# One written order for the work of an early-fusion block, and a position-weight product with swapped operands

## What was changed

The rules of `plan_items` are replaced by a written list, `ORDER`, which all engines follow. The list says for each item which engine empties it (`>V`, `>A`), and it has places of their own for the exponentials (`exp`), the reciprocals (`recip`) and the parts of the second layer norm (`moments`, `root`, `norm`). Its lines are stretches of one tiling of TensorE, by turns the full array and strips of 32 columns. Scores come up to two groups of four further ahead of the transposes. Five idle matmuls in the opening go. The position-weight product had the query weights as the stationary operand (16 matmuls of 18 columns each by the profile's records); now `gpos`, padded to 32 columns, is stationary, four matmuls of 193 columns fill four strips (`waT`), and two full transposes follow (`wa`). The mask comes from memory as bf16 words, so the cast on ScalarE goes and its transfer halves. GpSimd, not VectorE, does one rounding of the patch weights in the opening.

```diff
-BURST = 6
-WARM = {("peak",): 12, ("posg",): 4, ("tok", 1): 4, ("xnT", 0): 2, ("vt", 0): 2, ("xnT", 1): 4, ("vt", 1): 1}
+WARM = {("peak",): 12, ("posg",): 4, ("tok", 1): 4, ("xnT", 0): 2, ("vt", 0): 2}
...
-def plan_items(B, H, PAIRS, CHUNKS, HID, VH, LAG):
...
-    fill = [("k", 0, 0), ("k", 0, 1)]
-    fill += [(kind, 0, p) for p in range(2, PAIRS) for kind in "qk"]
-    order = band_order(CHUNKS)
-    for n, c in enumerate(order):
-        if n % BURST == 0:
-            for it in fill[0:2]:
-                add(*it)
-            fill = fill[2:]
-        add("T", 0, c)
-    def bands(a, z):
-        return [("T", 1, c) for c in order[a:z]]
-    filler = {0: [("aT", 3), ("aT", 4), ("q", 1, 0), ("k", 1, 0)], 1: bands(0, 4),
-              2: bands(4, 8) + [("q", 1, 1)], 3: [("k", 1, 1)] + bands(8, 10), 4: bands(10, 14), 5: bands(14, 18),
-              6: [("v", 3, 0)], 7: [("v", 4, 0)], 8: [("q", 1, 2)], 10: [("k", 1, 2)], 12: [("q", 1, 3)],
-              14: [("k", 1, 3)]}
-    G = B * per
-    early = {per + LAG + 8: ("y", 1), per + LAG + 9: ("y", 2), G + LAG - 3: ("x2T", 1), G + LAG - 2: ("x2T", 2)}
-    engines = {"y": "V", "x2T": "A", "f1": "A", "f2": "V"}
-    ready = []
-    for g in range(G + LAG):
-        if g < G and tiles[g % per][0] == 2:
-            add("s", g, eng="V")
-        elif g < G and tiles[g % per][1] % 4 == 0:
-            for q in range(4):
-                add("s", g + q, eng="V")
-        for it in filler.get(g, []):
-            add(*it)
-        if g >= LAG:
-            b, n = divmod(g - LAG, per)
-            t, h = tiles[n]
-            add("x", g - LAG)
-            if t < 2 and h % 4 == 3:
-                add("xt", b, h // 4, t)
-            if ready and ready[0][0] <= g:
-                nth = ready.pop(0)[1]
-                for c in range(3):
-                    add("o", nth, c)
-            if t == 2:
-                ready.append((g + O_FIRST, b * H // 4 + h))
-        if g in early:
-            add(*early[g], eng=engines[early[g][0]])
-    f1 = [("f1", 0, m) for m in range(HID)]
-    tail = []
-    for _, nth in ready:
-        tail += [f1.pop(0), f1.pop(0)] + [("o", nth, c) for c in range(3)] + [f1.pop(0), f1.pop(0)]
-    tail += [("y", 0), ("y", 3), ("y", 4)] + f1
-    tail += [("f2", 1), ("x2T", 3), ("x2T", 4), ("x2T", 0), ("f2", 2)]
-    tail += [("f1", 1, m) for m in range(HID)] + [("f2", 3), ("f2", 0), ("f2", 4)]
-    for it in tail:
-        add(*it, eng=engines.get(it[0]))
-    return items
+ORDER = """
+    peak>V posg>A tok:1>V tok:2>V xnT:0>A
+    vt:0>A vt:1>A waT>A
+    xnT:1>A tok:3>V tok:4>V xnT:2>A wa>A q:0.3>V v:1.1>V v:2.1>V norm:3.4 k:0.2>A k:0.3>A
+    aT:1>A ta>V aT:2>V
+    k:0.1>A xnT:3>A k:0.0>A xnT:4>A
+    T:0.0>V T:0.6>A T:0.14>A T:0.12>V T:0.1>A T:0.4>V T:0.5>A T:0.2>V T:0.3>A aT:0>A T:0.7>V T:0.10>A T:0.8>A
+    q:0.0>V v:4.1>V v:3.1>V q:0.1>A
+    T:0.17>A T:0.11>V T:0.9>V s:0>V s:1>V T:0.13>A aT:4>A aT:3>A exp:0 T:0.15>V T:0.16>V s:2>V s:3>V
+    k:1.1>V q:1.0>A k:1.0>A
+    T:1.0>V T:1.5>A exp:1 recip:0 exp:2 exp:3 T:1.11>V T:1.4>V s:4>V s:5>V s:6>V s:7>V T:1.2>A recip:1 T:1.7>V
+        exp:4 T:1.13>V
+    q:0.2>A recip:2 recip:3 exp:5 v:2.0>V exp:6 recip:4
+    T:1.16>A T:1.6>A T:1.15>V T:1.1>A
+    s:17>V exp:7 s:8>V
+    T:1.12>A recip:5 T:1.8>V T:1.14>A recip:6 T:1.9>A recip:7 s:9>V s:10>V exp:8 T:1.10>A s:11>V s:12>V T:1.3>A
+        s:13>V s:14>V s:15>V s:16>V
+    x:3>V exp:9 exp:10 exp:11 x:6>V exp:12 recip:8 v:4.0>A exp:13 q:1.1>A x:4>A recip:9 q:1.3>A exp:14 recip:10
+        x:5>V xt:0.0.0>A v:3.0>A recip:11 k:1.3>V recip:12 xt:0.0.1>V recip:13 exp:15 x:7>V recip:14 exp:16
+        exp:17 recip:15
+    T:1.17>A s:18>V s:19>V s:20>V s:21>V exp:18 s:24>V s:25>V exp:19 s:22>V s:23>V recip:16
+    x:8>A q:1.2>V exp:20 x:14>V exp:21 exp:22 x:12>A exp:23 recip:17 x:2>V recip:18 recip:19 recip:20 k:1.2>A
+        recip:21 v:1.0>A x:0>A x:16>V x:13>A recip:22 x:15>V
+    s:26>V s:35>V
+    x:11>A xt:0.1.0>V x:10>A recip:23 x:1>A exp:24 exp:25 exp:26 x:9>A x:17>A xt:0.1.1>A recip:24
+    s:27>V s:28>V o:0.0>V o:0.1>A o:0.2>V exp:27 s:29>V s:30>V recip:25 recip:26 exp:28 recip:27 s:31>V s:32>V
+        recip:28 o:1.0>A o:1.1>A o:1.2>V s:33>V s:34>V exp:29 exp:30
+    x:22>A xt:1.0.0>V recip:29 x:24>V y:2>V exp:31 recip:30 x:26>A exp:32 xt:1.0.1>V recip:31 x:20>V recip:32
+        x:28>V x:21>V exp:33 x:18>A x:23>A x:25>V x:19>A recip:33 y:1>V exp:34 moments:1.2 recip:34 root:1.2
+        exp:35 norm:1.2 x:32>A x:27>A x:29>A
+    o:2.0>A o:2.1>A o:2.2>A
+    x:30>A x:34>A x2T:1>A recip:35 x2T:2>A x:35>V xt:1.1.1>V x:31>V x:33>A xt:1.1.0>V f1:0.0>A f1:0.2>A
+    o:3.0>A o:3.1>V o:3.2>V
+    f1:0.5>A
+    y:0>V
+    y:3>V y:4>V f1:0.1>A moments:3.4.0 root:3.4.0 f1:0.4>A f1:0.3>A norm:3.4.0 f2:1>V x2T:3>A x2T:0>A x2T:4>A
+        f2:2>V f1:1.3>A f1:1.5>A f1:1.0>A f1:1.2>A f1:1.1>A f1:1.4>A
+    f2:0>V
+    f2:4>V f2:3>V
+"""
...
+def read_order(text):
+    steps = []
+    for word in text.split():
+        name, _, eng = word.partition(">")
+        kind, _, digits = name.partition(":")
+        key = tuple(int(d) for d in digits.split(".")) if digits else ()
+        steps.append((kind, key, eng))
+    return steps
...
-    items = plan_items(B, H, PAIRS, CHUNKS, HID, VH, LAG)
+    assert NP == 2 * TP and NT == 32 and U * H == 128 and STRIP * H == 32 and SPLIT * NB <= NS and PAIRS == 4 and H % 4 == 0 and B == 2
+    order = read_order(ORDER)
+    items = [step for step in order if step[2]]
+    at = iter(range(len(items)))
+    steps = [(kind, key, eng, next(at) if eng else None) for kind, key, eng in order]
...
-            sp.dma_start(maskf, bucket_mask[:, 0:REL + TREL]).then_inc(ld["mask"], 16)
-            sp.dma_start(own[:], bucket_mask[:, REL + TREL:]).then_inc(ld["own"], 16)
+            sp.dma_start(mask_words[:], bucket_mask).then_inc(ld["mask"], 16)
+            sp.dma_start(own[:], own_rows).then_inc(ld["own"], 16)
...
-            for nth in range(4):
+            root(0)
+            pool.wait_ge(scale_found, 2)
+            nc.gpsimd.tensor_scalar(wf, wf, scales[0:KP, 5:6], ROUND, ALU.mult, ALU.add).then_inc(w_rounded, 1)
+            for nth in (1, 2, 3):
...
-            for i, (kind, key, eng) in enumerate(items):
-                bank = psum[:, i % 8, :]
-                if kind == "s":
+            for kind, key, eng, i in steps:
+                if kind == "exp":
...
-                    src = bank[:, 0:KT * H * NB].rearrange("p (k f) -> p k f", k=KT)
-                    nc.scalar.activation(wv_s[0:KP, :, HDV:], src[0:KP], ACT.Copy, scale=DK ** -0.5)
-                    last = nc.scalar.copy(wv_s[BIAS:BIAS + 1, 0, HDV:], src[BIAS:BIAS + 1, 0, :])
+                    src = bank[:, 0:KT * 128].rearrange("p (k a f) -> p k a f", k=KT, a=PAIRS)[:, :, :, 0:2 * NB]
+                    for k, rows in enumerate((KP + 1, KP)):
+                        last = nc.scalar.copy(wv_s[0:rows, k, HDV:].rearrange("p (a f) -> p a f", a=PAIRS),
+                                              src[0:rows, k])
+                elif kind == "waT":
+                    nc.scalar.activation(waT_s[:, 0:KP], bank[:, 0:KP], ACT.Copy, scale=DK ** -0.5)
+                    nc.scalar.copy(waT_s[:, KP:KP + 1], bank[:, KP:KP + 1])
+                    last = nc.scalar.activation(waT_s[:, KP + 1:], bank[:, KP + 1:D + 1], ACT.Copy, scale=DK ** -0.5)
...
-                if (kind, *key) == ("xnT", NTILES - 1):
-                    act.wait_ge(ld["mask"], 16)
-                    nc.scalar.copy(mask[:], maskf).then_inc(mask_cast, 1)
...
+                if kind == "recip":
+                    g = key[0]
+                    dve.wait_ge(exp_done, g + 1)
+                    nc.vector.reciprocal(rsum[:, g:g + 1], esum[:, g:g + 1]).then_inc(recip_done, 1)
+                elif kind == "moments":
+                    for n in key:
+                        wait_emptied(dve, "y", n)
+                    moments(key)
+                elif kind == "norm":
+                    normalise(3 if key == (3, 4) else 4 if key == (1, 2) else 5, key)
...
-                    divide_round(1)
-                    clip(0)
-                    clip(1)
+                    clip_image(0)
+                    dve.wait_ge(w_rounded, 1)
+                    clip(w8, w_low)
...
                     wait_emptied(dve, "tok", key[0])
-                    moments((key[0],))
-                    if key[0] == 2:
+                    if key[0] == 1:
+                        moments((1,))
+                    else:
+                        gathered = gather((2,))
                         normalise(1, (1,))
-                        divide_round(2)
-                        clip(2)
+                        moments((2,), gathered)
+                        divide_round(1)
...
+                    wait_emptied(pe, "waT")
+                    for k, dims in enumerate((slice(0, KP + 1), slice(KP + 1, D + 1))):
```

(120 more changed lines are left out.)

## What the kernel has to compute

```python
h = fake_quant(patches of x) @ fake_quant(tok_w) + tok_b      # 2 x 256 image tokens, width 192
h = concat(h, txt)                                            # + 2 x 32 text tokens: N = 288
# attention on layernorm(h), 8 heads, DK = 64, DV = 96
q, k, v = x @ Wq / 8, x @ Wk, x @ Wv
content = (q + content_bias) @ k.T
pos     = relative_shift((q + pos_bias) @ (central_mask(n) @ Wpos).T)
h = h + softmax(content + pos) @ v @ Wout + bout
h = h + gelu(layernorm(h) @ w_in + b_in) @ w_out              # hidden width 768
```

## Where the time went without the edit

| | |
|---|---|
| median of 3 executions | 135.6 us (135.1 to 139.75) |
| profiled execution, own time | 134.94 us |
| span in the profile | 133.1 us |
| TensorE matmul (PE) busy | 123.9 us, 93% |
| TensorE weight load (PEld) busy | 79.8 us, 60% |
| VectorE (DVE) busy | 66.8 us, 50% |
| ScalarE (ACT) busy | 63.8 us, 48% |
| GpSimd (POOL) busy | 39.5 us, 30% |
| share of PE in the chain that ended last | 82% |

### One profiled run, no edit

The page is one execution under the profiler, slowest core; times in us unless marked ns, Lnnn a source line. Parts: engine busy times, 40 slices in busy tenths (PEclk is TensorE's granted clock), DMA queues, the critical chain, the costliest instruction groups (busy, mean ns, idle before and its releaser), DMA issues.

```text
span 133.1 us, 3418 instructions
## 1 busy us (share of the span) xinstructions
PE 123.9 (93%) x1183; PEld 79.8 (60%) x1183; DVE 66.8 (50%) x263; ACT 63.8 (48%) x204; POOL 39.5 (30%) x99
## 2 busy tenths in 40 slices
PE   6999999999998897999799889999969999999992
PEld 2354765466665653666455545776455679886881
DVE  2699319656459476486718634666530233510041
ACT  2112322784559867366916963954277210314400
POOL 6313073000029426063806841837050000300000
DMA  3999991000786968841000000000000000010011
GB/s 103 243 279 232 360 272 39 0 5 0 205 231 185 202 170 228 226 119 49 0 0 7 0 0 5 2 0 0 5 0 0 5 0 0 0 34 30 0 32 44
DMA packets 8192, 11.03 MB, mean 83 GB/s; under 512 B 1408, under 2 KB 6752, under 8 KB 8176
## 3 DMA queue, kind: packets, MB, share of 16 engines
q1 hardware_dynamic: 7552, 10.11, 28.0%
q10 hardware_dynamic: 336, 0.34, 1.2%
q0 software_dynamic: 288, 0.36, 1.1%
HBM read 5.06 MB, written 0.44 MB: 41 GB/s over the span
## 4 chain that ended last, share of the span: by engine, by line
PE 82%; DVE 5%; ACT 5%; POOL 3%; issue 3%; ACTq 0%
PE psum L857 10%; PE psum L969 9%; PE psum L996 9%; PE psum L871 9%; PE psum L794 7%; PE psum L1006 6%; PE psum L980 6%; PE psum L936 5%; PE psum L920 5%; PE psum L907 3%; DVE att L705 3%; ACT att L520 3%; PE psum L962 2%; POOL att L500 2%; PE psum L849 2%
## 5 line engine op out<-in xcount | busy, mean ns | idle before, releaser
L520 ACT ACTIVATE att<-att,nmax 128x288 f32<-128x288 f32 x36 | 18.9, 525 | 8.9 <-DVE nmax L705 8.9
L705 DVE CUSTOM_DVE_ANT_0 att<-psum,att 128x288 f32<-128x288 f32 x36 | 15.7, 446 | 5.2 <-PE psum L929 3.3
L497 POOL TENSOR_SCALAR textw<-att,rsum 128x32 f32<-128x32 f32 x32 | 9.3, 290 | 27.6 <-DVE rsum L643 27.6
L500 POOL TENSOR_SCALAR att<-att,rsum 128x256 f32<-128x256 f32 (+1 forms) x36 | 17.2, 480 | 1.0 <-DVE rsum L643 1.0
L936 PE MATMUL psum<-idf,att 128*128 128x128 f32 x72 | 13.5, 285 | 2.2 <-ACT attT L354 1.0
L936 PEld LDWEIGHTS psum<-idf,att 128*128 128x128 f32 x72 | 8.0, 141 | 9.5 <-issue 4.8
L996 PE MATMUL psum<-xnT,w_s 96*128 96x256 f32 (+1 forms) x48 | 12.5, 409 | 0.2 <-ACT xnT L529 0.2
L871 PE MATMUL psum<-wv_s,xnT 96*128 96x384 f32 (+2 forms) x32 | 12.6, 524 | 0.0
L969 PE MATMUL psum<-attT,v 128*32 128x288 f32 x192 | 12.5, 408 | 0.0
L475 POOL TENSOR_TENSOR rstd<-vareps,neghalf 128x1 f32<-128x1 f32 (+2 forms) x6 | 4.4, 726 | 26.3 <-DVE vareps L614 26.3
L794 PE MATMUL psum<-warm 128*128 128x512 bf16 x29 | 9.8, 478 | 1.2 <-DVE act_dummy L587 1.2
(11 more groups left out here) (112 smaller groups left out, 198.8 us busy)
## 6 DMA issues: line engine op xcount, KB each, us to landing
att<-tpos SPq DMA_DIRECT2D x32, 144.0 KB, 2.7
w_s<-in_w SPq DMA_DIRECT2D x2, 576.0 KB, 12.8
wv_s<-in_wv SPq DMA_DIRECT2D x1, 576.0 KB, 7.7
wo_s<-in_wout SPq DMA_DIRECT2D x1, 576.0 KB, 10.8
attT<-in_bucket_mask SPq DMA_DIRECT2D x1, 447.5 KB, 10.7
wqT_s<-in_wqT SPq DMA_DIRECT2D x1, 386.0 KB, 8.5
wq_s<-in_wq SPq DMA_DIRECT2D x1, 384.0 KB, 9.5
wk_s<-in_wk SPq DMA_DIRECT2D x1, 384.0 KB, 10.0
```

The lines of the kernel that those rows point to most:

```text
L500: nc.gpsimd.tensor_scalar(e, e, rsum[:, g:g + 1], 1.0, ALU.mult, ALU.mult).then_inc(weights_done, 1)
L520: nc.scalar.activation(e, e, ACT.Exp, bias=nmax[:, g:g + 1], scale=-1.0, accum_out=esum[:, g:g + 1]).then_inc(exp_done, 1)
L705: last = nc.vector.tensor_tensor_reduce(e, bank[:, 0:N], e, -1.0, BIG, ALU.add, ALU.min, nmax[:, g:g + 1])
```

## Measured

New time over old: 0.9303, so faster.

The kernel after takes 125.84 us (median of 4 runs, 125.3 to 126.67). The kernel before took 136.85 us in the median of its 4 runs (135.1 to 139.75). The ratio is 0.9303, with a 95% interval of 0.9192 to 0.9414: faster by about 7%, or 9.5 us by that ratio from 135.6 us. The time lies 0.2 us under the stated range of 126.0 to 133.0 us; the ratio times 135.6 us gives 126.15 us, just inside it. The direction was right, the size was forecast as 6.3 us.

The account below looks back on a forecast made before the run. The prediction took TensorE to bound the kernel, busy 123.9 of 133.1 us. Its terms 2.7 + 1.1 + 0.5 + 2.0 = 6.3 us led from 135.6 to 129.3 us, range 126.0 to 133.0 us.

Parts of the forecast that it names:

- The waits: Between 40 and 100 us TensorE waits 5.4 us for other engines; scores further ahead bring about half back, 2.7 us.
- The tilings: Grouping items by tiling: a change costs about 0.2 us, and about ten round trips fewer save 2 us.
- The opening: In the opening, 1.6 us saved: about 1.1 us from idle matmuls, 0.5 us from the position-weight product.
- swapped product: Position-weight product: four strip matmuls and two transposes take about 0.8 us instead of 1.30 us, 0.5 us saved.
- The feared slower kernel: Score bursts fill all eight banks, waits double, tiling gains nothing: about 139.4 us; chance 0.06 for slower by over 2%.

## Review

### Why the prediction was right in direction and too small in size

**The main cause.** The gain is the order's. With the old order and all the new operations the kernel took 134.44 us against 135.65 us for the kernel before, and with the written order 125.84 us: 8.6 us for the order, 1.2 us for the operations. The largest part of the order's gain is that TensorE, the limit throughout, no longer waits in the attention part: its idle time between 40 and 110 us fell from 5.58 to 0.42 us. The rest is busy time that went with the waits and with changes of tiling.

**The waits (forecast 2.7 us of 5.4): the term that was too small.** The prediction said that half of the waits would come back with scores further ahead and that "the rest stays, since one order for four engines still meets bursts of score evictions". For the lead alone this was right: transposes eight scores behind instead of four took the idle time from 5.58 to 3.00 us and the time from 135.65 to 131.82 us. The written order took away the other half too. Before, ScalarE stood 8.9 us at exponentials until VectorE had emptied the scores, and band copies that TensorE needed were queued behind it, in waits of 1.2 and 0.9 us. After, ScalarE stood there for 0.4 us. With only the exponentials put back at their scores, the kernel rose from 125.84 to 130.06 us and TensorE's idle time to 2.76 us. The loss went round through a transfer: late band copies, late bands, late scores. So the places of the exponentials are needed. They aren't enough: in the old order, with the greater lead and every exponential six items behind its score, ScalarE waited for VectorE at none of them, but TensorE still stood idle for 2.67 us, and the kernel took 130.12 us. That is about 0.5 us less than the 130.6 us that lead and new operations add up to, a difference no greater than the noise. What removes the second half is the placing of items, exponentials and copies together. No run shows which of the placings does it.

**A wait costs more than its idle time, which the prediction left out.** Two transposes took 0.22 us in the chain in a stream and 0.41 us right behind a wait, so such a wait costs about 0.19 us more that counts as busy. The 72 transposes fell from 13.5 to 10.8 us of busy time, in part for this reason. Nine waits of the middle at 0.19 us make an estimated 1.7 us. It is an upper estimate, since the text products behind two of them took only 0.08 us more (0.75 instead of 0.67 us). With the exponentials put back, and the same items in the same tilings, 2.62 us of added idle time came with 2.57 us of added busy time.

**The tilings (forecast 2.0 us): nearly right, in part by luck.** The item lists have 54 changes between full array, strips and 64-row scores before and 41 after; the entries to the full array from anything else fell from 25 to 13, those from strips from 19 to 9, the ten that the prediction counted. In the chain an entry to the full array from strips costs 0.2 us and one to strips 0.12 us. Two scores of 64 rows take 0.69 us and four take 1.17 us, so the entry to them costs 0.21 us, and the way out 0.12 us to strips and 0.15 to 0.2 us to the full array. At these prices the lists differ by about 2.3 us, an estimate. The prediction priced only the entries from strips to the full array. It left out seven changes fewer from the full array to strips (about -0.8 us) and four changes more to and from the scores (about +0.5 us), which largely cancel. With ten round trips put back into the kernel after, the stretch that holds them had 33.45 us of busy time instead of 30.36, at equal clock: 0.31 us for a round trip. The Trainium skill, TensorEngine Tiling (Array Packing), Key Properties, states that a change of the tiling mode drains TensorE. The trace agrees in that each change has a price; it doesn't show the drain itself.

**The opening (forecast 1.6 us): nearly right as a sum, wrong in a part.** Measured are 1.2 us, with an interval that reaches from 0.6 to 2.1 us by the ratio (0.9843 to 0.9956). The swapped product is shorter on TensorE, 0.5 us and two transposes instead of 1.30 us, but the kernel with the old product and all else new took 125.11 us, no more than 125.84 us. The traces suggest why: in the opening TensorE waits for loads and for the normalised rows, so work saved there can turn into waiting. The profiled execution shows 0.9 us for the position weights, and 0.5 us each for the identity, the value weights and the transposed query weights. The prediction took an unbroken row of busy digits for a bound by TensorE. The same opening, in the profile of the kernel with nothing but the greater lag, shows a wait of 1.2 us for VectorE and one of 0.6 us for the position weights; idle matmuls can hide such gaps. What the five idle matmuls, the mask and the rounding on GpSimd are worth one by one, no run shows.

**The sum.** 5.2 us of idle time, up to 1.7 us of restarts and 2.3 us of tilings (both estimated) and 1.2 us of the opening give up to 10.4 us, against 9.5 us by the ratio of the times. The parts aren't independent: lead and a fixed delay of the exponentials in the old order gave 130.12 us where 127.5 us was expected by adding. How much of the way from there to 125.84 us is the aimed place of each item and how much is tiling is told by idle time (2.25 us) and prices (almost 3 us, together more than the 4.3 us measured), not by a run of its own.

**The feared slower kernel.** Bursts of scores that fill all eight banks were priced at twice the waits of 5.4 us. The longest run of scores in the list is eight, not nine, and the idle time between 40 and 110 us was 0.42 us, so this didn't happen.

### What to carry to other kernels

When one engine is the limit and its waits are short and scattered, look at what the helpers do in their own order: an exponential that waits for another engine holds back every copy queued behind it, and a late copy can come back as a late transfer. Run the producer further ahead first, since that one number gave 3.8 us here, then give each blocking step a place of its own, and group items that use the matmul array in the same tiling. The place has to fit what each engine does at that moment: put back at their scores the exponentials cost 4.2 us, but the same fixed delay for all of them in the old order gave no more than 0.5 us. Busy time that consists of idle matmuls can be slack: half a microsecond less work on TensorE in such a stretch gave nothing here.

### What the runs showed of the hardware

After a wait of 1.87 us on TensorE its clock fell. In the kernel with split tilings the wait began at 65.1 us, and the windows view, in stretches of 2 us, shows (the number before the last two is the granted clock):

```profile
64.00:66.00 2.00, 1.10 (x7) 0.51 (x5) 0.00 (x0) 1.72 (x8) 1.04 (x3) 1.00 0.55 160
66.00:68.00 2.00, 1.03 (x5) 0.75 (x6) 1.55 (x9) 0.30 (x1) 0.00 (x0) 1.00 0.23 59
68.00:70.00 2.00, 2.00 (x7) 1.15 (x6) 1.92 (x12) 1.40 (x6) 1.07 (x3) 0.70 0.21 55
70.00:72.00 2.00, 2.00 (x9) 1.59 (x8) 0.44 (x4) 0.80 (x2) 2.00 (x7) 0.50 0.00 0
72.00:74.00 2.00, 2.00 (x24) 1.08 (x23) 1.50 (x7) 0.43 (x2) 1.77 (x5) 0.95 0.00 0
```

Mostly at 0.50, the 1.2 GHz level, a value product of 4 records took 2.24 us where it takes 1.29 us at 1.00 (2.4 GHz). The lower clock came after the wait had ended, while TensorE was busy again. All four executions of this kernel had a mean clock of 0.987. Waits of up to 1.2 us in the profiled execution of the kernel before left the clock at 1.00. That the wait lowered the clock is likely but not shown, because the clock also fell without one: in the one profile of the kernel after with the old product, the longest waits between 2 and 16 us were 0.59 and 0.49 us, and yet the windows view shows

```profile
14.00:16.00 2.00, 2.00 (x17) 1.86 (x17) 1.24 (x6) 0.84 (x3) 0.58 (x1) 0.78 1.08 379
16.00:18.00 2.00, 2.00 (x5) 1.15 (x5) 0.61 (x2) 0.00 (x0) 1.77 (x4) 0.50 0.99 250
```

The Trainium skill, TensorE: Matmul & The Clock Gate, Part 1, states that the lower level follows idleness and the higher one activity. The first trace agrees, and in both the clock came back while TensorE was busy; the second shows no idle stretch that would explain its fall.

Loads of the opening also vary from execution to execution. The profiled execution of the kernel after waited 0.5 us for the transposed query weights and began its first band item at 26.49 us; with the same opening and only the exponentials moved later on, it began at 24.9 us. A difference of one to two microseconds in a single profile's opening can therefore be chance.
